# Three projection stages written out group by group, their normalisation divided and begun two groups ahead, and fewer loads issued ahead of local attention

**Profiler page.** How to read it: one execution, slowest core, us unless ns; L and a number is a source line. 1 busy time by engine, 2 the same in 40 slices (tenths; PEclk the granted TensorE clock), 3 DMA queues, 4 the chain that set the end, 5 groups by cost and what they waited for, 6 DMA issues and landing times. The chain is left out here.

```text
span 5307.6 us, 136730 instructions
## 1 busy us (share of the span) xinstructions
PE 4553.6 (86%) x49113; PEld 2974.9 (56%) x49113; DVE 3816.8 (72%) x7312; ACT 3757.8 (71%) x5816; POOL 2427.9 (46%) x3042
## 2 busy tenths in 40 slices
PE   6589979996865668879857799999999999999997
PEld 4366656663532346656635366656665666656666
DVE  5489986663124569954346788888888888888883
ACT  5489974441215779967625499989998999989993
POOL 4423323330002333333327366666666666666664
PEclk9799989998777789989969799999999999999999
DMA  4645631116255546632257401010101001010106
GB/s 142 180 112 131 133 92 48 52 54 176 48 155 170 154 131 139 141 79 80 68 159 235 92 4 37 4 38 4 37 4 31 10 7 32 5 37 5 36 5 196
DMA packets 561499, 433.02 MB, mean 82 GB/s; under 512 B 226587, under 2 KB 542109, under 8 KB 549533
## 3 DMA queue, kind: packets, MB, share of 16 engines
q1 hardware_dynamic: 550173, 411.97, 30.0%
q10 hardware_dynamic: 11008, 16.78, 0.9%
HBM read 268.91 MB, written 159.74 MB: 81 GB/s over the span
## 5 line engine op out<-in xcount | busy, mean ns | idle before, releaser
L618 POOL TENSOR_TENSOR ga_p_lo<-ga_p,ga_p_hi 128x512 f16<-128x512 f32 x1281 | 1459.7, 1156 | 813.6 <-DVE ga_p_lo L779 755.2
L760 DVE TENSOR_REDUCE ga_part_max<-ga_mx 128x1 f32<-128x512 f32 x2096 | 1379.0, 686 | 179.8 <-PE ga_mx L634 168.2
L729 ACT ACTIVATE ga_p<-ga_st 128x1024 f32<-128x1024 f32 x1027 | 1051.2, 1024 | 251.1 <-PE ga_st L652 189.6
L732 ACT ACTIVATE ga_p_hi<-ga_st 128x1024 f16<-128x1024 f32 x1026 | 1045.7, 1019 | 2.8 <-issue 0.9
L634 PE MATMUL ga_mx<-ga_k_hh,ga_q_hl 128*128 128x512 f16 x2096 | 807.5, 386 | 80.2 <-DVE ga_part_max L760 44.4
L670 PE MATMUL ga_o_ps<-ga_v,ga_p_hi 128*128 128x65 f16 x8192 | 859.0, 193 | 7.5 <-issue 7.5
L672 PE MATMUL ga_o_ps<-ga_v,ga_p_hi 128*128 128x64 f16 x8192 | 861.0, 195 | 0.0
L674 PE MATMUL ga_o_ps<-ga_v,ga_p_lo 128*128 128x65 f16 x8192 | 856.3, 192 | 0.0
L670 PEld LDWEIGHTS ga_o_ps<-ga_v,ga_p_hi 128*128 128x128 f16 x8192 | 760.9, 96 | 95.6 <-issue 12.0
L672 PEld LDWEIGHTS ga_o_ps<-ga_v,ga_p_hi 128*128 128x128 f16 x8192 | 759.9, 97 | 63.2 <-issue 9.1
L650 PE MATMUL ga_st<-ga_q_hl,ga_k_hh 128*128 (+1 forms) x2054 | 780.4, 380 | 12.4 <-issue 11.2
(11 more groups left out here) (236 smaller groups left out, 8594.5 us busy)
## 6 DMA issues: line engine op xcount, KB each, us to landing
qk_local<-f_qks SPq DMA_DIRECT2D x128, 256.0 KB, 3.4
l_q<-qk_local SPq DMA_DIRECT2D x128, 256.0 KB, 5.3
l_k<-qk_local SPq DMA_DIRECT2D x128, 256.0 KB, 7.8
v_local<-f_vs SPq DMA_DIRECT2D x32, 520.0 KB, 3.3
att_local<-l_o SPq DMA_DIRECT2D x64, 256.0 KB
t_a<-att_local SPq DMA_DIRECT2D x32, 512.0 KB
x<-t_y SPq DMA_DIRECT2D x128, 128.0 KB
f_x<-x SPq DMA_DIRECT2D x32, 512.0 KB, 4.8
```

Source lines behind the costliest of these rows:

```text
L618: pool.tensor_tensor(p_lo[kp % RING][:, h, :], p32[kp % RING][:, h, :], p_hi[kp % RING][:, h, :], ALU.subtract).then_inc(low_pool, 1)
L729: act.activation(p32[kp % RING][:, :, :], st[kp % ST][:, :, :], ACT.Exp, scale=exp_scale)
L732: act.activation(p_hi[kp % RING][:, :, :], st[kp % ST][:, :, :], ACT.Exp, scale=exp_scale).then_inc(exp_done, 1)
L760: dve.tensor_reduce(part_max[:, k // KC, part:part + 1], mx[x][:, :], AX.X, ALU.max).then_inc(mx_read, 1)
```

**Old kernel.**

| what | value |
|---|---|
| median of 3 runs | 5311.52 us (5307.49 to 5323.68) |
| the profiled execution | 5309.38 us, its span 5307.6 us |
| busy share of the span: TensorE, VectorE, ScalarE, GpSimd | 86%, 72%, 71%, 46% |
| mean granted TensorE clock of the span | 0.932 of full speed |

**Computes.**

```python
def L0(x):   # local attention, 8 heads, 7 x 7 neighbours
    q, k, v = split(layernorm(x) @ qkv_w.T + qkv_b)
    out = softmax((q * 32 ** -0.5) . k_neighbours) . v_neighbours
    x = x + out @ proj_w.T + proj_b
    return x + gelu(layernorm(x) @ fc1_w.T + fc1_b) @ fc2_w.T + fc2_b

def L1(x):   # rfft2, a small block-diagonal network on the frequencies, irfft2, residual
    ...

def L2(h):   # local attention, 8 heads, 3 x 3 neighbours
    q, k, v = split((n1_w * arcsinh(h) + n1_b) @ qkv_w + qkv_b)
    out = softmax((q * 32 ** -0.5) . k_neighbours) . v_neighbours
    h = h + out @ proj_w + proj_b
    return h + gelu((n2_w * arcsinh(h) + n2_b) @ mlp_w1 + mlp_b1) @ mlp_w2 + mlp_b2

def L3(x):   # group normalisation (8 groups) and attention of 4 heads over all 4096 tokens
    xn = group_norm(x)
    q, k, v = heads(xn @ w_qkv)
    return xn + (softmax(q . k / 16) . v) @ w_out + b_out
```

**Change tried.** The front stages are written out group by group in place of a loop over pairs of groups. The input (and the coefficients of L3's normalisation) has three buffers in place of two. VectorE's normalisation is divided into a beginning (statistics, or square and magnitude), a sum and an end: the beginning and the sum are done for group g + 2 behind the end for group g + 1, and v of group g - 1 is split ahead of both. ScalarE does the logarithm of g + 1, the split of q and k of g, the square root of g + 2 and the copy of the transposed g + 1, in this order. v of a group is stored one group later, and the first group's input is loaded ahead of the constants and weights. Of the loads for local attention, the front stage issues the queries and keys of head 0 alone and the windows of 24 of the 32 patches; the local attention issues the other 8 patches' windows and then head 1's queries and keys at its start, and TensorE waits for them where it first needs them.

```diff
+    XB = 3
...
-        x_in = [ph.sb(f"x{u}", [P, TPG, C]) for u in range(2)]
+        x_in = [ph.sb(f"x{u}", [P, TPG, C]) for u in range(XB)]
...
-        def groups(eng):
-
-            with eng.Fori(0, GROUPS // 2 - 1) as i:
-                for u in range(2):
-                    yield i, u, True
-            for u in range(2):
-                yield GROUPS // 2 - 1, u, u == 0
...
         def _(sp):
...
+            load(0)
             for dst, src in loads:
                 sp.dma_start(dst, src).then_inc(vectors_in, 16)
             sp.dma_start(w[:, :, :], w_qkv.rearrange("(c p) n -> p c n", p=P)).then_inc(w_in, 16)
-
-            given, made = ahead if ahead else ([], [])
-            BEGIN, END = GROUPS // B, GROUPS - 1
+            for g in range(1, XB):
+                load(g)
             for dst, src in given:
                 sp.dma_start(dst, src).then_inc(ahead_in, 16)
             for g in range(GROUPS):
-                u, i = g % 2, g // 2
-                if g + 2 < GROUPS:
-                    sp.wait_ge(x_used[u], i + 1)
-                    load(g + 2, u)
-                store(g, u)
+                if g + XB < GROUPS:
+                    sp.wait_ge(x_used, g + 1)
+                    load(g + XB)
+                if xn_out is not None:
+                    sp.wait_ge(xn_ready, g + 1 + FREE)
+                    sp.dma_start(xn_out[g * GT:(g + 1) * GT].rearrange("(t p) f -> p t f", p=P),
+                                 xn[g % 2][:, :, :]).then_inc(xn_stored[g % 2], 16)
+                if g > 0:
+                    store_v(g - 1)
+                store_qk(g)
                 if made and g == BEGIN:
-                    for w_ in range(2):
-                        stored = (g + 2 - w_) // 2
-                        sp.wait_ge(qk_stored[w_], 16 * QK_UNITS * stored + FREE)
-                        sp.wait_ge(v_stored[w_], 16 * stored + FREE)
+                    for b in range(2):
+                        sp.wait_ge(qk_stored[b], 16 * QK_UNITS * ((g + 2 - b) // 2) + FREE)
+                        sp.wait_ge(v_stored[b], 16 * ((g + 1 - b) // 2) + FREE)
                 if BEGIN <= g < END:
                     n = len(made)
                     for dst, src in made[(g - BEGIN) * n // (END - BEGIN):(g - BEGIN + 1) * n // (END - BEGIN)]:
                         sp.dma_start(dst, src).then_inc(ahead_in, 16)
+            store_v(GROUPS - 1)
...
         def _(pool):
...
+            turned_low(0)
+            for g in range(GROUPS):
+                for m in range(QK_UNITS):
+                    pool.wait_ge(qk_hi, QK_UNITS * g + m + 1)
+                    pool.tensor_tensor(qks[g % 2][:, m, 1, :], lin[:, m, :], qks[g % 2][:, m, 0, :],
+                                       ALU.subtract).then_inc(qk_lo, 1)
+                if g + 1 < GROUPS:
+                    turned_low(g + 1)
...
         def _(act):
...
-            root_part(0, 0)
-            log_part(0, 0)
-            for i, u, more in groups(act):
-                g = 2 * i + u
                 for c in range(CH):
...
-                if more:
-                    root_part(i + u, 1 - u)
-                    log_part(i + u, 1 - u)
-                act.wait_ge(qk_stored[u], 16 * QK_UNITS * i + FREE)
                 for m in range(QK_UNITS):
-                    split(g, m, u)
...
+            root_part(0)
+            log_part(0)
+            copy_in(0)
+            root_part(1)
+            for g in range(GROUPS):
+                if g + 1 < GROUPS:
+                    log_part(g + 1)
+                split(g)
+                if g + 2 < GROUPS:
+                    root_part(g + 2)
+                if g + 1 < GROUPS:
+                    copy_in(g + 1)
...
         def _(dve):
...
+            def norm_begin(g):
+                xg = x_in[g % XB]
+                dve.wait_ge(x_loaded[g % XB], per_x * (g // XB + 1))
                 if kind == "layer":
+                    steps = Chain(dve, norm_steps, 2 * g)
                     for t in range(TPG):
+                        last = dve.bn_stats(stats[:, t, :], xg[:, t, :])
                     steps.link(last)
                     passed(dve, marker)
                     for t in range(TPG):
                         last = dve.bn_aggr(mv[:, t, :], stats[:, t, :])
                     last.then_inc(var_ready, 1)
+                if kind == "arsinh":
+                    dve.tensor_tensor(root[:, :, :], xg[:, :, :], xg[:, :, :], ALU.mult).then_inc(square_ready, 1)
+                    dve.scalar_tensor_tensor(aux[:, :, :], xg[:, :, :], -1.0, xg[:, :, :],
+                                             ALU.mult, ALU.max).then_inc(norm_steps, 1)
+            def norm_sum(g):
+                if kind == "arsinh":
+                    dve.wait_ge(norm_steps, g + 1)
+                    dve.wait_ge(root_ready, g + 1)
+                    dve.tensor_tensor(aux[:, :, :], aux[:, :, :], root[:, :, :], ALU.add).then_inc(sum_ready, 1)
+            def norm_end(g):
+                xg, yg = x_in[g % XB], xn[g % 2]
+                if g >= 2:
+                    dve.wait_ge(xt_ready, CH * (g - 1) + START)
+                    if xn_out is not None:
+                        dve.wait_ge(xn_stored[g % 2], 16 * (g // 2) + FREE)
+                if kind == "layer":
+                    steps = Chain(dve, norm_steps, 2 * g + 1)
                     dve.wait_ge(var_ready, g + 1)
                     dve.wait_ge(std_ready, g + 1)
                     steps.link(dve.reciprocal(rstd[:, :], std[:, :]))
                     for t in range(TPG):
+                        last = dve.tensor_scalar(yg[:, t, :], xg[:, t, :], mv[:, t, 0:1],
                                                  rstd[:, t:t + 1], ALU.subtract, ALU.mult)
                 if kind == "arsinh":
                     dve.wait_ge(log_ready, g + 1)
+                    last = dve.tensor_tensor(yg[:, :, :], aux[:, :, :], root[:, :, :], ALU.mult)
                 if kind == "group":
+                    steps = Chain(dve, norm_steps, g)
+                    a = ab[g % XB][:, 0:1, :].broadcast_to([P, TPG, C])
+                    b = ab[g % XB][:, 1:2, :].broadcast_to([P, TPG, C])
+                    steps.link(dve.tensor_tensor(aux[:, :, :], xg[:, :, :], a, ALU.mult))
+                    last = dve.tensor_tensor(yg[:, :, :], aux[:, :, :], b, ALU.add)
                 last.then_inc(xn_ready, 1)
                 dve.wait_ge(xn_ready, g + 1 + FREE)
+                dve.sem_inc(x_used, 1)
...
-            norm(0, 0)
+            norm_begin(0)
             dve.wait_ge(w_in, 16)
             dve.tensor_scalar(w_hi[:, :, :], w[:, :, :], WEIGHT_SCALE, None, ALU.mult).then_inc(w_split, 1)
+            norm_sum(0)
             dve.wait_ge(w_split, 1)
             dve.scalar_tensor_tensor(w_lo[:, :, :], w[:, :, :], WEIGHT_SCALE, w_hi[:, :, :],
                                      ALU.mult, ALU.subtract).then_inc(w_split, 1)
-            for i, u, more in groups(dve):
-                if more:
-                    norm(i + u, 1 - u)
-                split(i, u)
+            norm_end(0)
+            norm_begin(1)
+            norm_sum(1)
+            for g in range(GROUPS):
+                if g > 0:
+                    split(g - 1)
+                if g + 1 < GROUPS:
+                    norm_end(g + 1)
+                if g + 2 < GROUPS:
+                    norm_begin(g + 2)
+                    norm_sum(g + 2)
+            split(GROUPS - 1)
...
 class LocalTiles:
     HG = 4
+    THERE = PATCHES * 3 // 4
     def __init__(self, nc, stack, name, qk, v, ident, masks, heads, k):
         self.qk, self.v, self.heads, self.k = qk, v, heads, k
...
     def made(self):
-        return (self.head_loads(0) + self.head_loads(1)
-                + [self.window_load(self.vwin0, 0, 0, t, ch) for t in range(PATCHES) for ch in range(self.NC)])
+        return (self.head_loads(0)
+                + [self.window_load(self.vwin0, 0, 0, t, ch) for t in range(self.THERE) for ch in range(self.NC)])
 def local_attention_phase(nc, name, held, out, scale):
...
                             dst, src = held.window_load(vwin[x], group // NHG, x, t, ch)
                             sp.dma_start(dst, src).then_inc(v_loaded[x][t * PARTS // PATCHES], 16)
+            for t in range(held.THERE, PATCHES):
+                for ch in range(NC):
+                    dst, src = held.window_load(vwin[0], 0, 0, t, ch)
+                    sp.dma_start(dst, src).then_inc(v_loaded[0][t * PARTS // PATCHES], 16)
+            for dst, src in held.head_loads(1):
+                sp.dma_start(dst, src).then_inc(head_loaded[1], 16)
...
             def scores(s):
...
-                if t == 0 and pair > 0:
-                    pe.wait_ge(head_loaded[u], 128 * pair)
+                if t == 0 and pair + u > 0:
+                    pe.wait_ge(head_loaded[u], 128 * (pair + u))
...
                 b, x = divmod(group, NHG)
-                if t % (PATCHES // PARTS) == 0 and group > 0:
```

(108 more changed lines are left out.)

16 lines of the change are left out of this document (1 added, 15 removed).

**After the run.** Run time went down by 2.2%.

The changed kernel takes 5194.14 us (median; 5189.40 to 5201.37) against 5311.12 us: a ratio of 0.9777, 95% interval 0.9757 to 0.9797, some 117 us. The profiled execution's own time is 5201.37 us, its span 5199.5 us.

What follows compares the result with a forecast made beforehand. The prediction took VectorE's chain of v split and next normalisation to pace the front stages. Gains of 70 (L0), 70 (L2) and 25 us (L3), less 12 us of stall, some 152 us, gave 5160 us, between 5105 and 5230 us.

Steps and rivals of the forecast that it cites:

- VectorE's chain: Front stages: VectorE splits v of a group, only then normalises the next; TensorE stands until that ends; normalising ahead removes this.
- L0's 86.2 us: L0's front stage, kernel before: sum of TensorE's waits on the normalised input that the prediction blamed on VectorE's chain.
- L2's 95.5 us: L2's front stage, kernel before: sum of TensorE's waits on the normalised input that the prediction blamed on VectorE's chain.
- L2's stage, 70 us forecast: L2's front stage: ScalarE's 3.8 us wait goes in 16 groups, some 60 us, plus about 10 us at the end.
- L0's stage, 70 us forecast: L0's front stage: 24 us in the first half, some 30 us in the second, about 15 us at the end.
- The term for the first half: L0's front stage, first half: becomes bound by TensorE, about 3 us less in each of 8 groups, 24 us.
- The second half: L0's front stage, second half: a group falls from 18.4 us to 13 or 14 us, some 30 us.
- the given reason: L0's second half: SyncE's issuing counts; with 80 loads for 112, a group's window pieces take 8.2 us, not 11.4 us.
- The 15 us at the end of the stage: End of L0's front stage: loads the next stage no longer awaits shorten it by about 15 us.
- L3's stage, 25 us forecast: L3's front stage: already nearer to TensorE's own work, so 25 us of its 32.9 us of waits are gained.
- The local attentions, 12 us of stall forecast: Both local attentions: the moved loads, issued at the start, cost 6 us of stall in each, 12 us together.

**Why the prediction was right in its size and partly wrong in its causes.**

The forecast was 5160 us, between 5105 and 5230 us, and faster. The kernel takes 5194 us: faster, and inside the range, with 117 us gained of some 152 us forecast (its terms sum to 153 us).

**The main cause of the measured gain is a sum of three parts of about the same size.** With straight lines and fewer loads ahead of local attention, and the first input loaded ahead of the constants, the kernel takes 5267.52 us, some 42 us less than before. A third input buffer and the store of v one group later bring it to 5235.47 us, 32 us more. The normalisation begun two groups ahead brings the last 41 us, to 5194.14 us. By stages, L0's front stage lost 49.9 us (278.1 to 228.2), L2's 55.7 us (299.0 to 243.3), L3's 6.6 us (214.7 to 208.1). That the total falls inside the range is in part luck: the prediction gave no price to the buffer, the later store and the straight lines, and these made up for gains of the normalisation that did not come.

**The step that failed: that normalising two groups ahead takes VectorE's chain off TensorE's path in all three stages.** It does so in L2's alone. With all the rest of the change but the old order of the normalisation, L2's stage takes 282.1 us and with the new order 243.3 us; L0's takes 228.1 and 228.2 us, L3's 208.5 and 208.1 us. The code says why the wait stays in L0's and L3's: only the beginning is done two groups ahead. VectorE still splits v of group g - 1 ahead of the end of the normalisation of g + 1, so that the chain "matmuls of v, split, end of the normalisation, transposes" goes round once per group as before. In L3's stage there is no beginning at all (all of it is the end), and VectorE's order is that of the kernel before. But this chain is not all that holds these stages: with the end put ahead of the split, TensorE waits for it in the first group alone, and L0's stage still takes 222.4 us and L3's 206.9 us, as other waits take its place.

In L0's stage, what the beginning gave was lost on the end, at least in part: it now runs beside GpSimd's subtractions, and its four pieces take 4.64 us in place of 2.22 us (one group of each kernel). A run in which GpSimd waits until they are done has them at 1.38 us and L0's stage at 218.9 us. The Trainium skill, page "SBUF — State Buffer", section "SBUF: two separate sides", calls the port pair that VectorE and GpSimd share an exclusive lock: of a GpSimd instruction and a VectorE instruction that needs the pair (in a mode that uses two ports, or with two inputs from SBUF), whichever starts first has it for the whole instruction. The trace agrees: a piece takes 1.16 us, about as long as one subtraction of GpSimd (1.15 us), while four statistics instructions of VectorE take 1.41 us with or without GpSimd beside them.

The waits themselves were also read as more than they are. Of L0's 86.2 us in the kernel before, 15.0 us belong to the first group and 17.8 us to one group of the second half, in which VectorE itself stood for its input (the wait of VectorE in 140 to 180 us); L2's 95.5 us hold 23.3 us of the first group.

```profile
DVE f_stats L415 <- DMA f_x<-in_x: 15.1, 1, 15.1
```

**L2's stage, 70 us forecast, 55.7 us measured.** The mechanism held: ScalarE's wait of some 3.8 us per group for VectorE's square is gone, and ScalarE is the limit. Its group was forecast at 13 us and takes 13.7 us, so that 16 groups give 3.1 x 16 = 50 us and not 60. Its split of q and k takes 5.4 us (1639.91 to 1645.33 us) in place of 4.6: 0.3 us of it is a wait for TensorE's matmuls, and why the rest is slower is not shown. Of the 55.7 us, 38.8 us come from the order of the normalisation, some 10 us from the buffer and the store, and 7 us from the fewer loads.

**L0's stage, 70 us forecast, 49.9 us measured.** The term for the first half, that the stage becomes bound by TensorE and each of 8 groups takes about 3 us less (24 us), was too large. TensorE's transposes of group 8, first before and then after:

```profile
121.27 1.11 PE L302 MATMUL f_tp<-f_ident,f_xn 128*128 128x128 f32 x4 [2.90 <-DVE f_xn L425]
```

```profile
114.90 1.04 PE L300 MATMUL f_tp<-f_ident,f_xn 128*128 128x128 f32 x8
```

Those of the first group begin at 14.98 and 15.20 us, so that 8 groups gained 6.6 us, 0.8 us each. By SyncE's first store of q and k in a group, the 8 groups take 110.2 us before and 99.2 us after. TensorE is not bound by its own work there: it still stands 2.7 us for the normalised input in five of these groups. Group 8's store is nevertheless issued 20.1 us earlier (143.99 and 123.90 us), since the first group's already comes at 24.70 in place of 33.82 us, when the stores of q and k no longer stand behind that of v. With the straight lines alone the 8 groups take 101.3 us by their stores.

The second half came out as forecast: from group 8's store to the last group's (270.98 and 219.48 us) it lost 31.4 us for 30, and the last groups take 11.8 to 13.7 us. But not for the given reason alone. The fewer loads alone took 17.9 us off the stage, and the third buffer with the later store 20.1 us, which the prediction had passed over: with two buffers and v stored first, SyncE stands up to 6 us in a group, waiting for v while the next input could be loaded; with the change it issues almost without a gap.

The 15 us at the end of the stage did not come: from the last group's store to the first issue of the local attention it is 7.9 us before and 9.5 us after. The stage's end did not wait for the loads. SyncE's last wait for a transfer there, in the kernel before, is for the stores (256 to 290 us):

```profile
SPq L262 <- DMA qk_local<-f_qks: 3.0, 1, 3.0
```

**L3's stage, 25 us forecast, 6.6 us measured.** This was the largest miss against its size. The gain is the buffer's and the store's (214.9 to 208.5 us). The wait of TensorE on the normalised input was read as time to be won, but other limits lie close behind it: with the end of the normalisation put ahead of the split, this wait is gone but for the first group's, and the stage still takes 206.9 us, with TensorE waiting 28.4 us for GpSimd's part of the transposed input and VectorE 38.5 us for stores. VectorE and GpSimd slow each other here too. In these rows of the changed kernel the first normalising step starts before GpSimd's four subtractions and takes 1.23 us, the second runs beside them and takes 2.06 us, and the subtractions take 6.38 us, in place of 4.51 us in L0's stage with GpSimd kept off the normalisation:

```profile
2706.51 1.23 DVE L453 TENSOR_TENSOR f_aux<-f_x,f_ab 128x1024 f32<-128x1024 f32 x1
2707.77 2.06 DVE L454 TENSOR_TENSOR f_xn<-f_aux,f_ab 128x1024 f32<-128x1024 f32 x1
```

```profile
2706.70 6.38 POOL L284 TENSOR_TENSOR f_qks<-f_lin,f_qks 128x512 f16<-128x512 f32 x4 [3.66 <-ACT f_qks L380]
```

An estimate from the rows: if six subtractions of GpSimd at 1.15 us and VectorE's two normalising steps (1.23 us each), two conversions (0.43 us) and two subtractions (0.69 us) had to run one after the other, they would take 11.6 us; a group of the changed kernel takes 11.7 us. That this sets L3's pace is an inference; no run took it away.

**The local attentions, 12 us of stall forecast, none measured.** They take 490.6 and 381.8 us, 490.8 and 382.3 us before, and none of TensorE's waits in them is for a transfer.

**Given back elsewhere.** The frequency stages between L0 and L2, whose code is unchanged, take 388 to 391 us in all six kernels with straight lines and 379 to 380 us in the two with loops, 7.7 us of the change's result. They wait more for transfers (TensorE 29.0 us for the residual in place of 24.6 us). Why straight lines in other stages should do this stays open. L2's local attention also moves where its code is as before: 375.4 us with the straight lines alone, 382.3 us before. So a difference of a few us in one stage, taken from one profiled execution of each kernel, proves little by itself.

**What to carry to other kernels.**

Before a wait is counted as gain, write down the new order of the engine that ends it, for every variant of the stage: if an old member of the chain still stands ahead of the wanted step, the chain is only shorter, not gone. Then look at what the step will run beside: here a normalising step of VectorE took more than three times as long beside GpSimd's subtractions. And an engine that only issues transfers, in order, can be the pace of a stage: a store that it waits for holds up every load behind it. To see what a part of a stage gained, count by the engine's own work, as a store that has moved in its order shifts every mark that is set by it.

**What the runs showed of the hardware.**

- TensorE's granted clock fell after some of its short idle times. In the first half of L0's front stage it stood 2.9 to 3.8 us per group ahead of the transposes in the kernel before, and the granted clock of 40 to 100 us was 0.87: 0.50 (the 1.2 GHz level) in 53 to 56 us, after a gap of 3.8 us, and 1.00 (the 2.4 GHz level) in 57 to 66 us. With 1.4 us idle there, and 1.0 and 0.5 us within the group, in the run with the old order of the normalisation but the rest of the change, it was 1.00 throughout. The length of the gap alone does not decide it: in the changed kernel the clock fell after gaps of 2.7 us that ended at 52.83 and 66.36 us, and stayed at 1.00 after those that ended at 79.89 and 103.82 us. The rows are those of the kernel before, then of the changed kernel; the granted clock is the third number from the end:

```profile
53.00:56.00 3.00, 3.00 (x15) 2.47 (x15) 0.00 (x0) 3.00 (x7) 3.00 (x3) 0.50 0.53 164
57.00:66.00 9.00, 6.40 (x34) 2.95 (x32) 7.99 (x19) 2.95 (x7) 2.73 (x3) 1.00 0.43 144
```

```profile
68.00:71.00 3.00, 3.00 (x16) 2.13 (x15) 1.63 (x6) 2.59 (x5) 0.88 (x1) 0.50 0.73 208
71.00:100.00 29.00, 23.27 (x138) 13.15 (x137) 24.74 (x46) 18.87 (x32) 17.35 (x16) 1.00 0.45 148
101.00:115.00 14.00, 9.26 (x58) 5.58 (x58) 12.49 (x30) 7.99 (x14) 7.59 (x7) 1.00 0.50 160
```

- Issuing a piece of the windows of values (some 56 KB) took SyncE 0.71 us (8.57 us for 12), more than issuing 512 KB of input (0.47 us).
- VectorE's normalising step on 128 x 256 float32 took 0.35 us alone and 1.16 us beside GpSimd's subtraction; its statistics on the same tile took 1.41 us for four either way.
